# Sorted order inverted on chip, rows gathered block by block, and expert results stored where they are read back

**Profile.** One profiled execution on the slowest core, in us unless ns is written; L12 is line 12 of the kernel. 1 busy time (PEld: TensorE's weight loads), 2 busy tenths in 40 slices (PEclk: granted clock), 3 DMA queues, 4 the chain that ended last, 5 costly groups with the idle time before them and its releaser, 6 DMA issues. The chain is left out here.

```text
span 1162.5 us, 14990 instructions
## 1 busy us (share of the span) xinstructions
PE 1089.0 (94%) x5534; PEld 529.2 (46%) x5534; DVE 657.1 (57%) x895; ACT 571.2 (49%) x1057; POOL 136.5 (12%) x156
## 2 busy tenths in 40 slices
PE   5979999999999999999999999978969999999993
PEld 2433435434434434434433433435536666666652
DVE  3888776895776896676797685104312222222245
ACT  2138776775776776676777577622111111111110
POOL 4013000002000003000000013200540000000055
PEclk9979999999999999999999999979989999999997
DMA  6341170420220420211220201005820111111124
GB/s 169 86 135 34 29 233 6 104 62 15 48 57 5 105 57 6 61 30 32 57 49 19 61 2 60 5 5 202 304 91 19 46 46 46 46 46 46 37 75 152
DMA packets 48809, 78.06 MB, mean 67 GB/s; under 512 B 8290, under 2 KB 33507, under 8 KB 48739
## 3 DMA queue, kind: packets, MB, share of 16 engines
q1 hardware_dynamic: 42864, 66.86, 21.7%
q0 software_dynamic: 3072, 8.39, 2.3%
q10 hardware_dynamic: 2802, 1.85, 0.6%
HBM read 32.34 MB, written 16.52 MB: 42 GB/s over the span
## 5 line engine op out<-in xcount | busy, mean ns | idle before, releaser
L561 ACT ACTIVATE probs<-ring_ps 128x512 f32<-128x512 f32 (+1 forms) x832 | 443.6, 597 | 157.3 <-PE ring_ps L707 152.6
L822 DVE TENSOR_REDUCE mpart<-s_ps 128x2 f32<-128x1024 f32 x384 | 458.8, 1218 | 94.6 <-PE s_ps L694 93.2
L707 PE MATMUL ring_ps<-qst,kst 64*128 64x512 f32 (+1 forms) x832 | 233.4, 468 | 3.9 <-ACT probs L561 3.1
L722 PE MATMUL pv_ps<-probs,vp 128*32 128x512 f32 (+2 forms) x1664 | 224.3, 612 | 0.7 <-ACT probs L561 0.7
L707 PEld LDWEIGHTS ring_ps<-qst,kst 64*128 64x128 f32 (+1 forms) x832 | 102.0, 182 | 215.6 <-ACT probs L561 99.1
L694 PE MATMUL s_ps<-kst,qst 63*128 63x512 f32 (+1 forms) x1024 | 187.7, 406 | 7.5 <-DVE mpart L822 6.8
L1025 ACT ACTIVATE s_sb<-gu_ps 128x512 f32<-128x512 f32 x55 | 32.9, 598 | 274.6 <-PE gu_ps L1102 274.6
L1102 PE MATMUL gu_ps<-wgu,xbT 128*128 x312 | 140.3, 592 | 0.0
L1231 DVE TENSOR_TENSOR h_sb<-s_sb,gu_ps 128x512 f32<-128x512 f32 x55 | 37.8, 687 | 175.0 <-ACT s_sb L1025 175.0
L694 PEld LDWEIGHTS s_ps<-kst,qst 63*128 63x128 f32 x1024 | 92.5, 188 | 84.6 <-DVE mpart L822 58.2
L1102 PEld LDWEIGHTS gu_ps<-wgu,xbT 128*128 128x128 f32 x312 | 59.4, 190 | 58.0 <-issue 56.0
(11 more groups left out here) (131 smaller groups left out, 709.9 us busy)
## 6 DMA issues: line engine op xcount, KB each, us to landing
kst<-parts SPq DMA_DIRECT2D x45, 401.0 KB, 5.8
qst<-parts SPq DMA_DIRECT2D x48, 128.0 KB, 4.5
sorted_x<-zeros SPq DMA_DIRECT2D x1, 4992.0 KB, 16.4
xb<-sorted_x SPq DMA_DIRECT2D x39, 128.0 KB, 2.1
sorted_y<-ysb SPq DMA_DIRECT2D x39, 128.0 KB, 1.7
wgu<-in_WgT SPq DMA_DIRECT2D x16, 256.0 KB, 8.0
wgu<-in_WuT SPq DMA_DIRECT2D x16, 256.0 KB, 8.2
wd<-in_WdT SPq DMA_DIRECT2D x8, 512.0 KB, 9.7
```

The lines of the kernel that those rows point to most:

```text
L561: nc.scalar.activation(probs[0:w, m % NPB, h, :], ring_ps[0:w, bank(("st", idx)), :], ACT.Exp, scale=SCALE).then_inc(exp_done, 1)
L707: nc.tensor.matmul(ring_ps[0:w, bank(("st", idx)), :], kst[u % NKB][rows, h // 2, mt * P:mt * P + w], qst[u % NKB][rows, h // 2, :], start ...
L722: last = nc.tensor.matmul(pv_ps[32 * h:32 * h + c1 - c0, :], values[:, c0:c1], probs[0:w, m % NPB, h, :], start=(mt == 0), stop=(mt == MT ...
L822: nc.vector.tensor_reduce(mpart[:, :, p, t, q], s_ps[:, n % NSP], AX.X, ALU.max).then_inc(s_free, 1)
```

**Timings so far.**

| What | Before |
|---|---|
| median of 3 runs | 1165.88 us |
| profiled execution, own time | 1164.22 us |
| its span | 1162.5 us |
| TensorE busy (matmuls) | 1089.0 us, 94% |
| VectorE busy | 657.1 us, 57% |
| ScalarE busy | 571.2 us, 49% |
| GpSimd busy | 136.5 us, 12% |
| mean granted TensorE clock | 0.969 |
| HBM traffic | 32.34 MB read, 16.52 MB written |

**Task.**

```python
x = x + tanh(g_xattn[0]) * xattn(layernorm(x), ctx, ...)      # x: (4, 512, 256)
# mixture of experts, on h = layernorm(x)
def _expert(x, Wg, Wu, Wd):                                    # 256 -> 512 -> 256
    return jax.nn.silu(x @ Wg.T) * (x @ Wu.T) @ Wd.T
shared = _expert(h, Wg_s, Wu_s, Wd_s)
probs = jax.nn.sigmoid(jnp.einsum('bsh,eh->bse', h, Wr) + rb)
scores, idx = jax.lax.top_k(probs, 2)
cw = (jax.nn.one_hot(idx, 8) * scores[..., None]).sum(-2)
out = shared
for e in range(8):
    out = out + cw[..., e:e + 1] * _expert(h, Wg[e], Wu[e], Wd[e])
x = x + jnp.tanh(g_ffn[0]) * out
```

**Modification.** Rows are stored in their own order (`rows`): the tiles of the first three batches by SyncE in the last unit of the attention stage, the last four tiles by ScalarE's queue in the expert stage. The zero fill and the scatters go. The slot numbers are turned round on the chip: VectorE builds one-hot matrices of each pair's place in its block and of its block, 32 small products of TensorE add up, for each place of each block, the number of the pair that holds it, and VectorE makes from that the row to fetch (`token`) and the place to store to (`target`). GpSimd then gathers each block by one indirect DMA, five ahead, and stores each block's result by one indirect DMA into `picked`, in the order of rows, with unused places sent to rows behind. When all blocks are stored, SyncE loads `picked` by eight plain DMAs of 512 KB into space that held expert weights, and VectorE adds the two results of a tile straight into `x1` with weights multiplied by the gate beforehand: four tiles per job in jobs 51 to 54. Nine shared tiles run ahead of the blocks and seven behind; ranks are taken at job 3 where it was 2, and the inversion stands ahead of job 7. The accumulator `acc` goes, and `make_slots` and the combination stand behind the result's copy in a job.

```diff
 TOP = 2
 NBLK = (TOP * B * N - E) // P + E
 NXB = 4
-NYG = 4
-EARLY = 10
-GATHER_ORDER = list(range(EARLY, TT)) + list(range(EARLY))
+EARLY = 9
+SLOTS = TOP * B * N
+COMBINED = 4
+NCOL = NBLK + NBLK % 2
+HOT = 8
+AHEAD = 5
 LAST = slice(TT - NT, TT)
-AT_LOGITS, AT_RANKS = 1, 2
+AT_LOGITS, AT_RANKS, AT_INVERSE = 1, 3, 7
+AT_HOT = {4: (0, 1), 5: (2, 3)}
...
-        yg_dram = nc.dram_tensor("sorted_y", (NBLK * P, D), F32).ap()
+        rows_dram = nc.dram_tensor("rows", (B * N, D), F32).ap()
+        picked_dram = nc.dram_tensor("picked", (SLOTS + NBLK * P, D), F32).ap()
 
...
+                else:
+                    sp.wait_ge(xn2_ready, NT * (B - 1))
+                    sp.dma_start(rows_dram[0:LAST.start * P, :].rearrange("(t p) d -> p t d", p=P),
+                                 xn2[:, 0:LAST.start, :]).then_inc(rows_stored, 16)
                 if hg == 2 and b + 2 < B:
                     load_ctx(b + 2)
-                if u == 1:
-                    sp.dma_start(xg_dram.rearrange("(j p) d -> p j d", p=P),
-                                 zeros[:, None, :].to_broadcast([P, NBLK, D])).then_inc(zeroed, 16)
...
-            sp.wait_ge(zeroed, 16)
+            sp.wait_ge(rows_stored, 16)
...
-            def load_block(r):
-                if r >= NXB:
-                    sp.wait_ge(t_full, r - NXB + 1)
-                sp.dma_start(xb[:, r % NXB, :], xg_dram[r * P:(r + 1) * P, :]).then_inc(xb_loaded[r % NXB], 16)
-
-            sp.wait_ge(scattered, 16 * 2 * TT)
-            for r in range(NXB - 1):
-                load_block(r)
-            for r in range(NBLK):
-                if r + NXB - 1 < NBLK:
-                    load_block(r + NXB - 1)
-                sp.wait_ge(y_out, EARLY + r + 1)
-                sp.dma_start(yg_dram[r * P:(r + 1) * P, :], ysb[:, r % NXB, :]).then_inc(y_stored[r % NXB], 16)
-            for n, t in enumerate(GATHER_ORDER[TT - EARLY:]):
-                sp.wait_ge(combined, TT - EARLY + n + 1)
-                sp.dma_start(O["out"][t // NT, (t % NT) * P:(t % NT + 1) * P, :], x1[:, t, :]).then_inc(out_done, 16)
-            for n, t in enumerate(range(EARLY, TT)):
-                sp.wait_ge(y_out, EARLY + NBLK + n + 1)
+            for i in range(NXB):
+                sp.wait_ge(y_stored[i], 16 * ((NBLK - 1 - i) // NXB + 1))
+            for b in range(B):
+                for c in range(2):
+                    at = c * B * N + b * N
+                    sp.dma_start(picked[:, b, c], picked_dram[at:at + N, :].rearrange("(t p) d -> p t d", p=P)
+                                 ).then_inc(picked_loaded[b], 16)
+            for t, last, count in ends():
+                sp.wait_ge(y_out if last == "y_out" else combined, count)
                 sp.dma_start(O["out"][t // NT, (t % NT) * P:(t % NT + 1) * P, :], x1[:, t, :]).then_inc(out_done, 16)
...
-            pool.wait_ge(xn2_ready, NT)
-            pool.wait_ge(slots_ready, 1)
-            for t in range(TT):
-                for c in range(2):
-                    pool.indirect_dma_start(xg_dram[:], bass.IndirectOffsetOnAxis(ap=slot_i[:, c, t:t + 1], axis=0),
-                                            xn2[:, t, :], None).then_inc(scattered, 16)
-            for i in range(NXB):
-                pool.wait_ge(y_stored[i], 16 * ((NBLK - 1 - i) // NXB + 1))
-            for n, t in enumerate(GATHER_ORDER):
-                if n >= NYG:
-                    pool.wait_ge(combined, n - NYG + 1)
-                for c in range(2):
-                    pool.indirect_dma_start(yg[:, n % NYG, c, :], None, yg_dram[:],
-                                            bass.IndirectOffsetOnAxis(ap=slot_i[:, c, t:t + 1], axis=0)
-                                            ).then_inc(gathered[n % NYG], 16)
+
+            def gather(r):
+                if r >= NXB:
+                    pool.wait_ge(t_full, r - NXB + 1)
+                pool.indirect_dma_start(xb[:, r % NXB, :], None, rows_dram[:],
+                                        bass.IndirectOffsetOnAxis(ap=token[:, r:r + 1], axis=0)
+                                        ).then_inc(xb_loaded[r % NXB], 16)
+
+            pool.wait_ge(rows_stored, 16)
+            pool.wait_ge(token_ready, 1)
+            for r in range(AHEAD):
+                gather(r)
+            pool.wait_ge(target_ready, 1)
+            for r in range(NBLK):
+                if r + AHEAD < NBLK:
+                    gather(r + AHEAD)
+                pool.wait_ge(y_out, EARLY + r + 1)
+                pool.indirect_dma_start(picked_dram[:], bass.IndirectOffsetOnAxis(ap=target[:, r:r + 1], axis=0),
+                                        ysb[:, r % NXB, :], None).then_inc(y_stored[r % NXB], 16)
...
+                if i == 0:
+                    act.wait_ge(xn2_ready, NT)
+                    act.dma_start(rows_dram[LAST.start * P:LAST.stop * P, :].rearrange("(t p) d -> p t d", p=P),
+                                  xn2[:, LAST, :]).then_inc(rows_stored, 16)
...
+
+            def inverse():
+                at = 3 * TT * E
+                for n in range(2 * TT):
+                    c, t = divmod(n, TT)
+                    if n % HOT == 0:
+                        pe.wait_ge(hot_ready, n // HOT + 1)
+                    last = nc.tensor.matmul(t_ps[:, at:at + NCOL], hot_row[:, c, t, :], hot_blk[:, c, t, :],
+                                            start=(n == 0), stop=(n == 2 * TT - 1))
+                last.then_inc(held_full, 1)
...
             for i in range(JOBS + 2):
+                if i == AT_INVERSE:
+                    inverse()
...
-                nc.vector.tensor_copy(slot_i[:], slot_f[:]).then_inc(slots_ready, 1)
-
-                own(nc.vector.tensor_tensor(past[:, :, 0:E - 1], rows_f[:, :, None].to_broadcast([P, NBLK, E - 1]),
+                own(nc.vector.tensor_copy(slot_i[:], slot_f[:]))
+                own(nc.vector.tensor_scalar(lane_i[:], slot_i[:], P - 1, None, ALU.bitwise_and))
+                own(nc.vector.tensor_copy(lane[:], lane_i[:]))
+                own(nc.vector.tensor_tensor(first_row[:], slot_f[:], lane[:], ALU.subtract))
+
+            def make_hot(g):
+
+                if g > 0:
+                    dve.wait_ge(hot_ready, g)
+                c, t = divmod(HOT * g, TT)
+                tiles = slice(t, t + HOT)
+                nc.vector.tensor_tensor(hot_row[:, c, tiles], col[:, None, :].to_broadcast([P, HOT, P]),
+                                        lane[:, c, tiles, None].to_broadcast([P, HOT, P]), ALU.is_equal)
+                own(nc.vector.tensor_tensor(in_blk[:], rows_f[:, None, :].to_broadcast([P, HOT, NCOL]),
+                                            first_row[:, c, tiles, None].to_broadcast([P, HOT, NCOL]), ALU.is_equal))
+                nc.vector.tensor_tensor(hot_blk[:, c, tiles], in_blk[:],
+                                        ids[:, c, tiles, None].to_broadcast([P, HOT, NCOL]), ALU.mult
+                                        ).then_inc(hot_ready, 1)
+
+            def make_lists():
+
+                dve.wait_ge(held_full, 1)
+                own(nc.vector.tensor_copy(held[:], t_ps[:, 3 * TT * E:3 * TT * E + NBLK]))
+                own(nc.vector.tensor_scalar(second[:], held[:], float(B * N), float(-B * N), ALU.is_gt, ALU.mult))
+                own(nc.vector.tensor_scalar(token_f[:], held[:], -1.0, 0.0, ALU.add, ALU.max))
+                own(nc.vector.tensor_tensor(token_f[:], token_f[:], second[:], ALU.add))
+                nc.vector.tensor_copy(token[:], token_f[:]).then_inc(token_ready, 1)
+
+                own(nc.vector.tensor_tensor(past[:, :, 0:E - 1], rows_f[:, 0:NBLK, None].to_broadcast([P, NBLK, E - 1]),
                                             base[:, None, 1:E].to_broadcast([P, NBLK, E - 1]), ALU.is_ge))
                 own(nc.vector.tensor_reduce(owner_f[:], past[:, :, 0:E - 1], AX.X, ALU.add))
                 nc.vector.tensor_copy(owner[:], owner_f[:]).then_inc(owner_ready, 1)
+
+                own(nc.vector.scalar_tensor_tensor(out=pad[:], in0=held[:], scalar=0.0, in1=trash[:],
+                                                   op0=ALU.is_equal, op1=ALU.mult))
+                own(nc.vector.scalar_tensor_tensor(out=target_f[:], in0=held[:], scalar=-1.0, in1=pad[:],
+                                                   op0=ALU.add, op1=ALU.add))
+                nc.vector.tensor_copy(target[:], target_f[:]).then_inc(target_ready, 1)
+                own(nc.vector.tensor_scalar(gated[:], top[:, :, 0:2], tg[:, 1:2], None, ALU.mult))
...
-                if t is not None and t >= EARLY:
-                    dve.wait_ge(combined, GATHER_ORDER.index(t) + 1)
+                if t is not None:
+                    if t >= EARLY and i + 2 > EARLY + NBLK + 3 + t // COMBINED:
+                        dve.wait_ge(combined, t + 1)
                     nc.vector.scalar_tensor_tensor(out=x1[:, t, :], in0=y_ps[:, 0:D], scalar=tg[:, 1:2],
...
-                if t is not None:
-                    dst = acc[:, t, :]
```

(138 more changed lines are left out.)

**After the run.** The edit saved 3.0% of the run time.

| What | Before | After |
|---|---|---|
| median | 1165.54 us of 10 runs | 1130.96 us of 10 runs |
| profiled execution, own time | 1164.22 us | 1129.56 us |
| its span | 1162.5 us | 1127.8 us |
| first shared product, start | 796.36 us | 795.83 us |
| first block's gate and up product, start | 870.99 us | 852.95 us |

The ratio of after to before is 0.9702, 95% interval 0.9678 to 0.9727: the kernel is 3.0% faster. Of the 34.7 us by which the span shrank, 0.5 lie ahead of the expert stage, 17.5 between its first product and the first block's, 1.7 in the 39 blocks, and 14.9 behind the last block, where there is now one shared tile more.

A forecast was written before the change was run, and what follows sets the result against it. TensorE was taken to set the expert stage's pace, except for waits at both ends. Last block's down product near 1095, then 28 and 9 us, gave 1132; 4.7 more gave span 1137, about 1138.5 on the runs' clock; predicted 1138, likely 1128 to 1150.

The forecast's parts named there:

- The wait of 11.6 us for the first block goes: Ahead of the first block: TensorE's 11.6 us idle until all 32 scatters land was to leave the path.
- The wait of 2.5 us for the counts: Early expert stage: perhaps 2.5 us of waiting was to go, since the ranks come one job later.
- The inversion costs about 4 us: Ahead of the first block: 32 added small products, about 4 us, taken from 16 such products in 1.95 us.
- The last block's down product ends near 1095: End of the blocks: 1110.7 - 11.6 - 2.5 + 4 - 5.6 = 1095.
- Five full jobs behind the last block, 28 us: Behind the last block: five full jobs of 5.6 us each, 28 us.
- 9 us for the last two down products: At the end: two more down products, held up by the last group's combination on VectorE, put at 9 us.
- 4.7 us for the last store: Very end: 4.7 us for the last store, as before, taking 1132 to a span of 1137.
- the forecast span of 1137: Whole kernel: 1132 and 4.7 us for the last store, about 1138.5 on the clock of the runs.
- Moving a shared tile from the front to the back shifts the last block 5.6 us: Expert stage: one tile moved behind the blocks was to end the last block's down product about 5.6 us earlier.
- Slower, if the gathers and stores per block fall behind: In the blocks: two DMAs of 1.25 us plus landing exceeding the 5.8 us job; slower by over 0.5% had 0.03.
- The 1172 us named for that case: Time if half a microsecond were lost per block and picked rows came late, undoing the whole gain.

**Why the prediction was right, and where its sizes were off.**

**The main cause.** The time fell from 1165.54 to 1130.96 us (ratio 0.9702, 0.9678 to 0.9727) because two serial chains of 32 indirect DMAs on GpSimd, their starts about 1.26 us apart, left the path. The one at the front had TensorE idle for 11.6 us before the first block; the one at the back ran from 1113.8 to 1154 us and held VectorE, TensorE and the stores. The changed kernel issues 78 indirect DMAs in place of 64, but one gather and one store per block, beside 5.8 us of TensorE work, so that GpSimd's busy time rises from 136.5 to 151.1 us and none of it ends last. With the scatters, the zero fill and the plain block loads put back on the changed kernel, the time was 1155.46 us and TensorE had one wait of 23.2 us; with the plain result stores and the serial gathers at the end put back it was 1149.68 us, and TensorE waited 14.8 us for VectorE, which waited for them.

The two together cost 10 us more (24.9 and 19.2 us of span from the first expert product) than the whole change gained there (34.1), because neither puts back exactly what was there. The scatters put back start 5.3 us later in the stage than in the kernel before, where ranks are taken one job earlier, and their chain is 2.3 us longer. The gathers put back start 4.9 us after the last block's down product, where before it was 3.1, and from the last gather to the end it is 10.8 us, where before it was 8.4. So the cause is shown, and the prices are those of these two kernels: by stretch, the change gained 17.5 us ahead of the first block, 1.7 in the blocks and 14.9 behind the last one, although one shared tile of 5.6 us moved from the first stretch to the last.

**The wait of 11.6 us for the first block goes.** Right: the first block's turn starts at 851.0 us with no idle time before it. It is close: the block's rows landed at 850.6 us. The wait of 2.5 us for the counts went too, as forecast; that it went because the ranks are taken one job later is read from the program, and no run changed that alone.

**The inversion costs about 4 us.** Too small by 1.3: the job with the inversion took 10.9 us, where its neighbours took 5.6. The 32 products make 3.6 us of that, near twice the 1.95 us of 16 similar ones. The other 1.7 are the gate and up products behind them, which took 5.38 us instead of 3.6. TensorE was busy without a gap ahead of them, 4.00 of 4.00 us at a granted clock of 1.00 of full speed (2.4 GHz); then the clock was 0.64 over 3 us and 0.79 over the next 3, so partly at the lower of its two levels (1.2 GHz). With the inversion in two groups of 16, one job apart, the slow products were gone and the first block's turn came 1.7 us earlier, counted from the start of the stage. The Trainium skill, "TensorE: Matmul & The Clock Gate", under "What's actually happening", says that the clock is set by how busy the array has been recently. If busy is read as the profile's busy time, this trace disagrees, and the measurement decides: the busy share did not announce the drop.

**What was left out ahead of the first block.** The sum had no term for the pause of 0.48 us in which TensorE waits for the list of experts, which VectorE makes behind the inversion, and which lengthened its job by 0.7 us. The pause was there with the inversion in two groups and gone with ten shared tiles ahead, and in three traces TensorE went on 0.90 us after VectorE had finished the list.

**The last block's down product ends near 1095.** It ended at 1091.0, 4.0 us earlier, although the inversion and the pause made it 2.0 later. Four things that the sum left out gave 6.0 us. In the kernel before, TensorE also waited 1.3 us for VectorE's copy at 821.8 us, and the two jobs with this wait and the one for the counts were another 0.5 us longer than their waits, 1.8 together. The products behind its idle stretch of 11.6 us were slow, at a granted clock of 0.52, and cost 2.0 us (3.46 us for a down product that takes 1.89). In the blocks 1.7 us were its waits for plain block loads. The last 0.5 us lie ahead of the expert stage, and their cause is not shown. So a long wait on TensorE was worth more than its length here.

**Five full jobs behind the last block, 28 us.** Right: 1091.0 to 1119.0 us.

**9 us for the last two down products, 4.7 us for the last store.** Both too long: 6.7 and 2.1 us. The first was an estimate of how far the last combination (VectorE's additions of the two expert results) holds the products up; the trace has 0.2 and 1.6 us of waiting, since TensorE's down product runs beside the combination. The second was read as the time of one store, but was six stores, all ready, one behind the other in SyncE's queue. With only the order of stores changed in the kernel before, the same stretch took 2.25 us and the span from the first expert product fell by 2.1 us. These two terms and the one above, 4.0 + 2.3 + 2.6, are the 9 us by which the forecast span of 1137 missed the 1127.8. All but the inversion and the pause erred to the same side, so the measured 1130.96 lies near the lower end of the range of 1128 to 1150.

**Moving a shared tile from the front to the back shifts the last block 5.6 us.** True, and worth almost nothing in the changed kernel: with ten tiles ahead instead of nine the last block ended 4.9 us later, and the expert stage took 0.3 us more in all, since TensorE has work throughout and the jobs behind the blocks only have to cover the loads. With the scatters put back in front, a tenth tile ahead saved 4.7 us. Each is one run.

**Slower, if the gathers and stores per block fall behind.** They did not: each holds GpSimd for 0.97 to 0.99 us, 2 us of a job of 5.8, and the trace has no wait of TensorE for a block. The 1172 us named for that case was not worked out: half a microsecond in each of 39 blocks is 19.5 us, which makes 1158.

**What to carry to other kernels.**

Count the serial DMAs of one engine between the last producer and the first consumer, and price the chain by the distance of its starts times its number; a scatter and a gather per block beside the block's products can issue more indirect DMAs in all and keep none of them on the path. What makes that possible has a price of its own, here 5.3 us for the inversion and 0.7 for the wait for its lists. Before a stretch ahead of or behind such a chain is lengthened or shortened, ask what it covers: a tenth tile ahead saved 4.7 us beside the chain and cost 0.3 us without it. And do not read the tail of a profile as a latency before looking how many transfers stand in the last queue.

**What the runs showed of the hardware.**

- A run of 32 products with 128x128 weights and 40 columns, 3.8 us, was followed by a granted clock of 0.64 and 0.79 over the next 6 us; two runs of 16, each 2.05 us and with 5.4 us of larger products between them, were followed by 1.00. The 16 logit products of 8 columns at 805 us were not followed by a drop either. In all of them TensorE counts as busy.
- GpSimd's scatters of 128 rows of 1 KB start 1.27 us apart in the kernel before, its gathers 1.25. Three of the first six scatters took 1.48 to 1.89 us instead of 0.96 in the kernel with the scatters put back, all between 830 and 838 us, when VectorE was making the one-hot matrices. That they disturb each other was not tested.
- Both chains of 32 scatters have one pause of 2.3 us, before the 29th, where the others are 0.3; neither chain of 32 gathers has one. The cause is open.
- Indirect stores landed 2.4 us after issue and indirect gathers 2.8 us after (medians), while the plain block loads and result stores of before took 2.1 and 1.7 us.
